# Last layer, first pass: destination rows by one-hot product and copy, source rows gathered with an add, edge weights on two row groups

### What is the reference?

```python
src, dst = (edge_index[0], edge_index[1])
msg_s = (s_n @ Ws_src)[src] + (s_n @ Ws_dst)[dst]
msg_v = jnp.einsum('ncx,cd->ndx', v_n, Wv_src)[src] + jnp.einsum('ncx,cd->ndx', v_n, Wv_dst)[dst]
y0, y1 = (rsh[:, 0], rsh[:, 1:4])
w1 = rbf @ W_rbf                                   # 16 -> 224
m1_s, m1_v = _cg_tp(msg_s, msg_v, y0, y1, w1)   # w1 in five parts; elementwise products, dot and cross with y1
a = (m1_s @ W_alpha).reshape(e, H, AS_)            # scores
val_s = m1_s @ Ws_val
val_v = jnp.einsum('ecx,cd->edx', m1_v, Wv_val)
val_v = val_v * jax.nn.sigmoid(val_s @ Wg)[..., None]
val_s = jax.nn.sigmoid(val_s)
m2_s, m2_v = _cg_tp(val_s, val_v, y0, y1, w2_ss, w2_sv, w2_vs, w2_vv0, w2_vv1)
hs = (m2_s @ Ws_vlin).reshape(e, H, AS_)
hv = jnp.einsum('ecx,cd->edx', m2_v, Wv_vlin).reshape(e, H, AV, 3)
```

### What was edited?

The destination rows are no longer gathered. A group's destination indices are broadcast to all partitions, VectorE compares them with the node number of each partition in the tile's window of 128 nodes, and TensorE multiplies the one-hot tile by the node rows that lie in SBUF (`skip`); ScalarE copies the product to the buffer that the source rows are then gathered onto by a DMA that adds. For tiles that cross a window's border the rows of the source table and of the destination table are summed ahead of the pass into an extension of the source table, and the indices that point there are made during layer 1. The copy of `y` moves from VectorE to ScalarE, the two turns share banks 2 and 3, and the edge weights of two tiles go to two banks from rows 0 to 15 and rows 32 to 47 of TensorE. The index preparation (`border_tiles`, one step of it in each group of layer 1's pass) is cut from the diff.

```diff
...
+            v.rows = fore[:, 0:3200].rearrange("p (b t c) -> p b t c", b=AHEAD, c=DIM)
+            v.keys = fore[:, 3200:4224].bitcast(I32).rearrange("p (b t n) -> p b t n", b=2, n=P)
+            v.turned = fore[:, 4224:5248].rearrange("p (b t n) -> p b t n", b=2, n=P)
...
+        def dst_rows_mm():
+
+            return bank[:, 5, 0:2 * DIM]
...
+                    attrs = a["edge_attr_16"][:, g * 512:(g + 1) * 512].rearrange("k (t o n) -> o k t n", o=2, n=P)
+                    for odd in range(2):
+                        sp.dma_start(T.rb[32 * odd:32 * odd + 16, b, :].rearrange("k (t n) -> k t n", n=P),
+                                     attrs[odd]).then_inc(s.rbf_in1 if b else s.rbf_in0, 16)
+
+                def dst_keys(g):
+                    b = g % 2
+                    if g >= 2:
+
+                        sp.wait_ge(s.dst_turned, g - 1)
+                    sp.dma_start(T.keys[:, b].rearrange("p t n -> p (t n)"),
+                                 a["dst_row"].rearrange("(g n) -> g n", n=GROUP * P)[g:g + 1, :].rearrange("o n -> (o n)")
+                                 .partition_broadcast(P)).then_inc(s.dst_keys_in1 if b else s.dst_keys_in0, 16)
...
+                sp.wait_ge(s.border_rows, 16 * MORE)
+                sp.dma_start(src_table[ROWS:ROWS + MORE * P].rearrange("(k p) c -> p k c", p=P), T.border).then_inc(s.border_kept, 16)
+                unrolled(GROUPS, [(0, lambda g: rbf(g) if g >= 2 else None), (-2, lambda g: dst_keys(g) if g >= 2 else None), (5, keep_h)])
...
-                def gather_both(g):
-                    b = g % DEPTH
-                    if g >= DEPTH:
-
-                        pool.wait_ge(s.rows_added, g - DEPTH + 1)
+                for k in range(MORE):
+                    gather(T.border[:, k, :], src_table[0:ROWS], border_src_i[:, k:k + 1], last_row).then_inc(s.border_src_in, 16)
+
+                pool.wait_ge(s.border_src_in, 16 * MORE)
+                for k in range(MORE):
+                    pool.indirect_dma_start(T.border[:, k, :], None, dst_table, bass.IndirectOffsetOnAxis(ap=border_dst_i[:, k:k + 1], axis=0),
+                                            compute_op=ALU.add, bounds_check=last_row, oob_is_err=True).then_inc(s.border_rows, 16)
+
+                pool.wait_ge(s.border_kept, 16)
+
+                def gather_by_src(g):
+                    b = g % AHEAD
+
+                    pool.wait_ge(s.gd_out, 2 * g + 2)
                     for t in range(GROUP):
                         e = g * GROUP + t
-                        gather(T.gs[:, b, t, :], src_table, src_i[:, e:e + 1], last_row).then_inc(
-                            got[3][b], 16)
-                        gather(T.gd[:, b, t, :], dst_table, dst_i[:, e:e + 1], last_row).then_inc(
-                            got[3][b], 16)
-                unrolled(GROUPS, [(0, gather_both)])
+                        pool.indirect_dma_start(T.rows[:, b, t, :], None, src_table, bass.IndirectOffsetOnAxis(ap=put_i[:, e:e + 1], axis=0),
+                                                compute_op=ALU.add, bounds_check=last_src_row, oob_is_err=True).then_inc(got[3][b], 16)
+                unrolled(GROUPS, [(0, gather_by_src)])
...
-                        act.activation(T.w[:, b, at + t, 0:96], bank[:, 0, t * 256:t * 256 + 96], ACT.Copy,
+                        act.activation(T.w[:, b, at + t, 0:96], bank[:, t, 0:96], ACT.Copy,
                                        scale=y[:, h * 2 + t:h * 2 + t + 1, 0])
-                    act.activation(T.w[:, b, at:at + 2, 96:224], bank[:, 0, :].rearrange("p (t c) -> p t c", t=2)[:, :, 96:224],
-                                   ACT.Copy).then_inc(s.w3_out, 1)
+                    act.activation(T.w[:, b, at:at + 2, 96:224], bank[:, 0:2, 96:224], ACT.Copy).then_inc(s.w3_out, 1)
+
+                def dst_rows_out(h):
+                    g, at = h // 2, h % 2 * 2
+                    if at == 0 and g >= AHEAD:
+
+                        act.wait_ge(s.m1_done, g - AHEAD + 1)
+
+                    act.wait_ge(s.dst_rows_mm, h + 1)
+                    act.activation(T.rows[:, g % AHEAD, at:at + 2, :].rearrange("p t c -> p (t c)"), dst_rows_mm(),
+                                   ACT.Copy).then_inc(s.gd_out, 1)
+
+                def turns(h):
+                    if h % 2 == 0:
+                        g = h // 2
+                        if g >= 3:
+
+                            act.wait_ge(s.m2_done, g - 2)
+                        windows_of_y = bass.AP(y, g * GROUP * 6 + 1, [[ALL_TILES * 6, P], [6, GROUP], [1, 3], [1, 3]])
+                        act.activation(T.turns[:, g % 3].rearrange("p t (r i) -> p t r i", r=3), windows_of_y, ACT.Copy).then_inc(s.turns_out, 1)
...
-                unrolled(TILES // 2, [(-3, m1_turned), (1, linear_out), (-3, values_out), (0, m2_turned),
-                                      (-6, weights_by_y0_3)])
+                unrolled(TILES // 2, [(-3, m1_turned), (1, linear_out), (-3, values_out), (0, m2_turned), (-3, by_y0),
+                                      (-10, dst_rows_out), (-6, weights_by_y0_3), (-6, turns)])
...
-                        last = nc.tensor.matmul(bank[:, 0, t * 256:t * 256 + 224], T.rb[0:16, b, (at + t) * P:(at + t + 1) * P],
-                                                wt["rbf"][:], start=True, stop=True)
+                        rows = slice(32 * t, 32 * t + 16)
+                        last = nc.tensor.matmul(bank[:, t, 0:224], T.rb[rows, b, at * 64:at * 64 + P],
+                                                wt["rbf"][rows], start=True, stop=True)
...
-                    turn3(T.f, h, 1, s.m1_turned)
+                    if h >= 4:
+
+                        pe.wait_ge(s.m2_in_sbuf, h - 3)
+                    elif h:
+
+                        pe.wait_ge(s.m1_in_sbuf, h)
+                    turn3(T.f, h, 2, s.m1_turned)
+
+                def dst_rows(h):
+                    g, at = h // 2, h % 2 * 2
+                    if h % 8 == 0:
+                        n = min(16, TILES - 2 * h)
+                        pe.load(held[0:n], tile_window_i[0:1, 2 * h:2 * h + n])
+                    if at == 0:
+
+                        pe.wait_ge(s.dst_turned, g + 1)
+                    if h:
+
+                        pe.wait_ge(s.gd_out, h)
+                    for t in range(2):
+                        window = pe.snap(held[(2 * h + t) % 16], min_val=0, max_val=WINDOWS - 1)
+                        last = nc.tensor.matmul(gd[:, t * DIM:(t + 1) * DIM], T.turned[:, g % 2, at + t, :],
+                                                skip[:, bass.ds(window, 1), 0:DIM].rearrange("p o c -> p (o c)"),
+                                                start=True, stop=True)
+                    last.then_inc(s.dst_rows_mm, 1)
...
-                    turn3(T.f2, h, 4, s.m2_turned)
+
+                    pe.wait_ge(s.m1_in_sbuf, min(h + 4, TILES // 2))
+                    if h > TILES // 2 - 4:
+
+                        pe.wait_ge(s.m2_in_sbuf, h)
+                    turn3(T.f2, h, 2, s.m2_turned)
...
-                unrolled(TILES // 2, [(-3, turn_m1), (1, linear), (-3, values), (0, turn_m2), (-6, edge_w3)])
+                gd = dst_rows_mm()
+                unrolled(TILES // 2, [(-3, turn_m1), (1, linear), (-3, values), (0, turn_m2), (-10, dst_rows), (-6, edge_w3)])
...
+                    if l == 1 and g >= 8:
+                        next(border, None)
...
-                    windows_of_y = bass.AP(y, g * GROUP * 6 + 1, [[ALL_TILES * 6, P], [6, GROUP], [1, 3], [1, 3]])
-                    V_.tensor_copy(T.turns[:, b].rearrange("p t (r i) -> p t r i", r=3), windows_of_y).then_inc(dve_own, c.step())
-                    turned = c.n
                     if g:
 
                         dve.wait_ge(s.m1_done, g)
 
-                    dve.wait_ge(got[3][depth], (g // DEPTH + 1) * (16 * 2 * GROUP))
-                    tt(m, T.gs[:, depth], T.gd[:, depth], ALU.add).then_inc(s.rows_added, 1)
-
-                    dve.wait_ge(s.rows_added, g + 1)
-                    dve.wait_ge(dve_own, turned)
+                    dve.wait_ge(dve_own, c.n)
+                    if g >= 2:
+
+                        dve.wait_ge(s.m2_done, g - 1)
+                    if g >= 4:
+
+                        dve.wait_ge(s.h_done, g - 3)
+
+                    dve.wait_ge(s.turns_out, g + 1)
+
+                    dve.wait_ge(got[3][depth], (g // AHEAD + 1) * (16 * GROUP))
                     nine_products(mv, g)
...
-                unrolled(GROUPS, [(-1, m1), (0, m2), (2, edge_out)])
+                def first_turned(g):
+
+                    dve.wait_ge(s.dst_keys_in1 if g % 2 else s.dst_keys_in0, 16 * (g // 2 + 1))
+                    if g >= 2:
+
+                        dve.wait_ge(s.dst_rows_mm, 2 * g - 2)
+                    turned(g, 0)
+                    turned(g, 1)
+
+                def others_turned(g):
+                    turned(g, 2)
+                    turned(g, 3).then_inc(s.dst_turned, 1)
+
```

(150 more changed lines are left out.)

5 lines of the change are left out of this document (2 added, 3 removed).

### What did one profiled run look like?

One profiled execution on the slowest core, in us unless ns is written; L12 is line 12 of the kernel. 1 busy time (PEld: TensorE's weight loads), 2 busy tenths in 40 slices (PEclk: granted clock), 3 DMA queues, 4 the chain that ended last, 5 costly groups with the idle time before them and its releaser, 6 DMA issues. The chain is left out here.

```text
span 7980.6 us, 110610 instructions
## 1 busy us (share of the span) xinstructions
PE 7037.4 (88%) x32406; PEld 4813.5 (60%) x32406; DVE 6580.0 (82%) x18417; ACT 3693.0 (46%) x9602; POOL 5364.8 (67%) x4078
## 2 busy tenths in 40 slices
PE   6999999997999999899999788888888888888488
PEld 3444444444555555555555477777787777777366
DVE  7999999996788888688888677777787777777785
ACT  2444444443333333433333355555555555555385
POOL 1777777773577777377777188888888888887000
PEclk7999999996899999799999778888888888888698
DMA  7999999998222222122222133322222222222263
GB/s 211 167 168 170 167 169 165 166 162 189 52 65 66 66 65 61 37 68 69 69 69 69 32 68 76 73 68 71 73 76 69 74 70 72 72 72 71 68 192 107
DMA packets 459687, 776.87 MB, mean 97 GB/s; under 512 B 96721, under 2 KB 310966, under 8 KB 458838
## 3 DMA queue, kind: packets, MB, share of 16 engines
q0 software_dynamic: 274944, 469.50, 32.1%
q1 hardware_dynamic: 180038, 299.69, 12.3%
q10 hardware_dynamic: 4112, 0.62, 0.1%
HBM read 464.60 MB, written 304.85 MB: 96 GB/s over the span
## 5 line engine op out<-in xcount | busy, mean ns | idle before, releaser
L1446 DVE TENSOR_TENSOR work<-work 128x256 f32<-128x256 f32 (+5 forms) x5726 | 2483.9, 472 | 70.3 <-DMA work<-src_sum 27.6
L624 POOL DMA_INDIRECT fore<-node_table,src_i x1664 | 1709.7, 1027 | 655.9 <-issue 504.4
L662 POOL DMA_INDIRECT src_sum<-work,put_i x832 | 1325.2, 1593 | 557.1 <-ACT work L836 384.6
L624 POOL DMA_INDIRECT fore<-src_table,src_i x784 | 1218.3, 1554 | 406.8 <-issue 238.6
L624 POOL DMA_INDIRECT fore<-dst_table,dst_i x784 | 1090.0, 1390 | 238.9 <-issue 238.9
L1233 PE MATMUL bank<-work 128*128 128x384 f32 (+1 forms) x3328 | 1198.8, 503 | 10.4 <-DVE work L1446 10.4
L1330 PE MATMUL bank<-ident,work 128*128 128x128 f32 x4704 | 733.5, 297 | 444.4 <-DVE work L1446 444.4
L1233 PEld LDWEIGHTS bank<-work 128*128 128x128 f32 x3328 | 603.2, 191 | 688.2 <-issue 313.6
L1446 DVE TENSOR_TENSOR work<-work,bank 128x384 f32 (+6 forms) x2080 | 908.0, 437 | 78.4 <-issue 70.7
L1330 PEld LDWEIGHTS bank<-ident,work 128*128 128x128 f32 x4704 | 572.3, 151 | 566.7 <-DVE work L1446 506.0
L848 ACT ACTIVATE work<-bank 64x512 f32<-64x512 f32 x416 | 245.8, 591 | 1436.6 <-PE bank L1200 1436.6
(11 more groups left out here) (246 smaller groups left out, 13200.5 us busy)
## 6 DMA issues: line engine op xcount, KB each, us to landing
edge_h<-work SPq DMA_DIRECT2D x196, 320.0 KB, 2.3
work<-edge_h SPq DMA_DIRECT2D x196, 320.0 KB, 3.4
work<-keys SPq DMA_DIRECT2D x196, 256.0 KB, 5.8
fore<-node_table,src_i POOLq DMA_INDIRECT x1664, 2.7
work<-in_edge_attr SPq DMA_DIRECT2D x196, 128.0 KB, 5.9
src_sum<-work SPq DMA_DIRECT2D x4, 6240.0 KB, 37.5
work<-src_sum SPq DMA_DIRECT2D x100, 240.0 KB, 4.3
src_sum<-work,put_i POOLq DMA_INDIRECT x832, 5.9
```

What stands on the lines that cost most here:

```text
L624: return pool.indirect_dma_start(dst, None, table, bass.IndirectOffsetOnAxis(ap=idx, axis=0), bounds_check=bound, oob_is_err=True)
L662: pool.indirect_dma_start(src_sum[t], bass.IndirectOffsetOnAxis(ap=put_i[:, e:e + 1], axis=0), E.run[:, g % 2, t * 480:(t + 1) * 480], Non ...
L1446: return V_.tensor_tensor(o, p, q, op)
```

### How fast was the old version?

| what | before |
|---|---|
| median of the unprofiled runs | 7612.11 us |
| span of the profiled execution | 7980.6 us |
| TensorE busy | 7037.4 us (88%) |
| VectorE busy | 6580.0 us (82%) |
| ScalarE busy | 3693.0 us (46%) |
| GpSimd busy | 5364.8 us (67%) |
| source gathers of the last layer, 4589.2 to 7372.6 us | 784 of 1554 ns |
| destination gathers of the last layer, 4590.5 to 7374.0 us | 784 of 1390 ns |
| granted TensorE clock, 5700 to 6000 us | 0.87 |

### Faster or slower?

The kernel now needs 1.8% less time.

The changed kernel takes 7475.23 us (median of four runs, 7468.57 to 7478.03) against 7608.74 us of the kernel before in the same comparison: ratio 0.982, 95% interval 0.9806 to 0.9834, 133 us less. The forecast was 7300 us, the range ended at 7460 us.

A forecast was written before the change was run, and what follows sets the result against it. GpSimd's gathers bound the pass at 14.3 us a group; 12.0 us after gives 450 us, less about 90 and 20 us of preparation leaves 340 us, taken as 310 us: 7300 us, range 7130 to 7460.

The forecast's parts named there:

- the forecast's own sum: Last layer's first pass: (14.3 - 12.0) x 196 = 450 us gained, before the preparation ahead of it is set against that.
- 110 us put down for preparation: Ahead of the pass: border gathers with landings and a write, about 90 us, plus some 20 us of layer 1 index work.
- group after: Last layer's first pass, changed kernel: about 12.0 us a group of four tiles, with register loads and shared turn banks.
- 30 us were taken off for it: Whole kernel: gain lowered from 340 us in the profile to 310 us, as unprofiled waits for gathers may be smaller.
- The one-hot products: TensorE in the pass: four products of 160 columns a group, about 1.5 us, judged from two tiles of 224 columns.
- an allowance for shared turn banks and register loads: Last layer's first pass: counted in the expected 12.0 us a group, beside TensorE's 11 to 12 us; no separate size given.
- An adding gather: GpSimd in the pass: four gathers a group, about 4 x (1.54 + 0.30) = 7.4 us, so GpSimd no longer sets the pace.
- The forecast's way to slower: Pass: shared turn banks make TensorE wait at the lower clock, 14.6 us a group, about 7,780 us; chance of slower 0.07.
- The sums for border edges: Ahead of the pass: 48 serial border gathers, 48 x 1.54 = 74 us, plus landings and a write, about 90 us.
- The index work in layer 1: Layer 1: index work for the change, some 20 us set against the gain.

### Why was the prediction wrong?

**The mechanism of the pass before was right; the direction came right by two errors that offset each other.** The forecast was that the kernel would get faster because GpSimd's eight gathers a group set the pace of the last layer's first pass. With the destination gathers taken out of the kernel before, and nothing put in, the kernel took 7372 us instead of 7644 us, and VectorE ran its 11.05 us a group without a wait. But with the 12.4 us a group of the timed kernel in place of 14.3 us, the forecast's own sum would have come out slower: (12.4 - 12.0) x 196 is 78 us, less than the 110 us put down for preparation. That the kernel got faster all the same it owes to a group after that was priced too high.

**The step that failed was the base.** The sum took 14.3 us a group, read from the one profile of the kernel before, as that of the timed kernel: (14.3 - 12.0) x 196 = 450 us. That profile's span was 7980.6 us, 369 us above the median; it was noted, and 30 us were taken off for it. A second profile of the same kernel (7640.4 us) has 12.4 us a group, with last-layer gathers of 1337 and 1154 ns instead of 1554 and 1390 ns and all earlier layers within 13 us. In it the pass is 355 us shorter, so that nearly the whole 369 us was in the term that the change was to remove, and should have been taken off it. What differs is a kind of gather that took over 3 us: 148 of 1568 in the first profile, 9 in the second, which together ran 401 us and 24 us beyond the 1.01 us of an undisturbed one.

**The group after was overpriced.** Forecast 12.0 us, measured 11.1 us. The one-hot products were put at up to 1.5 us a group from the 224-column weights; they add 0.64 us a half, 1.3 us a group. The weights of two tiles on two row groups take 0.65 us instead of 1.02 us a half. TensorE's own work comes to an estimated 10.8 us a group (11.5 us in a run with both tiles on one row group, less 2 x 0.37 us), and the other 0.3 us is put down to waiting; the rest of the 12.0 us, an allowance for shared turn banks and register loads, was not needed. VectorE, forecast at 10.8 to 11.3 us, works for about 10.7 us. An adding gather was priced at the 1.54 us of the gathers before, four to a group 7.4 us; at 1747 ns and 0.30 us between them four take 8.2 us, which still stays under 11.1 us. The granted clock of the pass is 1.00, where it had been 0.86 in the first profile before and 0.92 in the second. The forecast's way to slower, TensorE waiting at the lower clock, didn't come about. This error of 0.9 us a group (176 us) went the other way and hid half of the first.

**The preparation was priced well in total.** The sums for border edges were put at about 90 us: from the barrier (4604.45 us) to the first main gather (4692.49 us) it is 88 us, and without them the kernel took 7390.5 us instead of 7474.0 us, 83.5 us less. The parts were not as priced: the 48 gathers, put at 1.54 us each, took 1.01 us where they are plain and 1.55 us where they add, with 0.30 us between them, 77 us in all. The index work in layer 1 was put at 20 us; the last layer's first gather comes 15.3 us later than in the first profile of the kernel before (4604.45 instead of 4589.15 us) and 2.4 us later than in the second (4602.1 us), and in a second profile of the changed kernel it comes at 4597.3 us, before that of the latter; so the index work is lost in the spread of these starts.

**The main cause of the measured outcome:** the pass loses its wait for gathers, but that wait was smaller in the timed kernel than in the profile, and part of the gain is paid back ahead of the pass. Between the second profile of the kernel before and that of the changed kernel, the pass goes from 2,430 us (12.4 us a group, first gather to last, 4602.1 to 7032.0 us) to 2,165 us (4692.5 to 6857.8 us), 265 us less; the border sums give back 88 us, the later start of the layer 2 us, and the stretch from the last gather to the end 8 us (616.6 instead of 608.4 us, probably as the gathers now run further ahead). 265 - 88 - 2 - 8 is 167, and the spans differ by 166 us (7640.4 and 7474.4 us). In the comparison that gave the result the kernel before was 33 us faster than in that profile, hence 133 us; in another comparison, on 7686.6 us, the ratio was 0.9724. The pass can hardly gain more because the next engines stand close behind: at 11.1 us a group VectorE is busy for 387 of 400 us, and with the products added TensorE has as much to do. With the edge weights of both tiles back on one row group, the kernel took 7542.6 us.

### What carries over to other kernels?

When the profiled execution is much longer than the timed ones, find out which stage carries the difference before a gain is counted from it; if it is the wait that the change removes, the gain shrinks by all of it. Where one engine only just sets the pace, the ceiling of its removal is the next engine's own work: here VectorE at 11.05 us and TensorE at 10.5 us stood close behind 12.4 us, so about 270 us, as measured without the destination gathers, was all there was. Preparation ahead of a pass that no other work covers counts nearly in full, and here took 83.5 us of it.

### What had not been expected of the hardware

The same gather instruction took 1.01 us beside an idle VectorE and 1.84 to 1.99 us in two that began inside a VectorE product of 128x1152 with two inputs from SBUF. Begun beside the run of narrower products after it, some took over 3 us, up to 3.73 us: 148 of 1568 in one profile and 9 in another of the same kernel, a difference of 377 us. The kernel before, held by its gathers, ran in 7599 to 7713 us, and in 7981 us once, while the changed kernel, whose GpSimd has time to spare, stayed within 7468 to 7482 us in two comparisons. An adding gather to SBUF takes GpSimd 1547 ns at least where a plain one takes 1007 ns. With TensorE hardly waiting any more, the granted clock of the pass rose from 0.86 (0.92 in the second profile) to 1.00, so that the kernel with more TensorE work had that engine busy for less time: 6874.7 us against 6903.0 us in the second profile.
